# Unread bf16 products of 512 columns between TensorE's groups in the edge passes of a four-layer graph network

### Which function is being tuned?

```python
# layer 0, twice: attention over the 106250 edges, one way and back
a = leaky_relu(xt[row] @ att[:H] + et[col] @ att[H:], 0.2)
ex = exp(a - segment_max(a, col)[col]); alpha = ex / segment_sum(ex, col)[col]
eout = segment_sum((Binv[col] * stoich * alpha)[:, None] * xt[row], col)
nout = segment_sum((Dinv[row] * stoich * alpha)[:, None] * eout[col], row)
# layer 1: message passing
h = relu(concatenate([x[row], x[col]], -1) @ mW1 + mb1); agg = segment_sum(h @ mW2 + mb2, col)
# layer 2: gated MLP messages, GELU, LayerNorm, segment_sum by edge_dst
# layer 3, twice: attention with 4 heads
e = leaky_relu(e_src[src] + e_dst[dst], 0.2); ex = exp(e - segment_max(e, dst)[dst])
out = segment_sum(h[src] * (ex / denom[dst])[:, :, None], dst)
```

### Which lines change?

A helper issues `n` products of 512 bf16 columns (an identity as weights, the same identity repeated as moving data) into a part of PSUM that nothing reads. It is called between PE's parts of a turn: three times 2 in `a`, twice 2 in `b`, twice 3 in `f`, twice 4 in `c`, three times 4 in `e`; `d` is left as it was. All else is the same.

```diff
+        def busy_pe(pe, out_, n):
+            for _ in range(n):
+                pe.matmul(out_, identb[:, 0:out_.shape[0]], identb.unsqueeze(1).broadcast_to([128, 4, 128]), start=True, stop=True)
# a_pe
                     t.then_inc(S.pt, 1)
+                busy_pe(pe, PS[:, 2, :], 2)
                 if f := turn(j, u, 7):
...
                     mm.then_inc(S.ag, 1)
+                busy_pe(pe, PS[:, 2, :], 2)
                 if f := turn(j, u, 2):
...
                     t.then_inc(S.xt, 1)
+                busy_pe(pe, PS[:, 2, :], 2)
                 if f := turn(j, u, 4):
# b_pe
                     bits_pe(pe, 1, *f, bTBt, 6, 2)
+                busy_pe(pe, PS[64:128, 6, :], 2)
                 if f := turn(j, u, 5):
                     sum_pe(pe, at, *f, bOH, bR, AGb, 2)
...
                     mm.then_inc(S.sv, 1)
+                busy_pe(pe, PS[64:128, 6, :], 2)
                 if f := turn(j, u, 1):
                     turn_pe(pe, at, *f, bOH, f[1] % 2, 2)
# f_pe
                     k_pe(pe, *f)
+                busy_pe(pe, PS[64:128, 6, :], 3)
                 if f := turn(j, u, 4):
                     sum_pe(pe, at, f[0], f[1] % 4, fSTo, bR, AGb, 2)
+                busy_pe(pe, PS[64:128, 6, :], 3)
# c_pe
+                busy_pe(pe, PS[:, 0, :], 4)
                 if f := turn(j, u, 3):
                     sum_pe(pe, at, f[0], f[1] % 4, cSTo, cR, AGb, 2)
+                busy_pe(pe, PS[:, 0, :], 4)
# e_pe
                     mm.then_inc(S.s2, 1)
+                busy_pe(pe, PS[64:128, 4, :], 4)
                 if f := turn(j, u, 1, NO, UO):
                     spread(*f, 2)
...
                     t.then_inc(S.pt, 1)
+                busy_pe(pe, PS[64:128, 4, :], 4)
                 if f := turn(j, u, 1, NO, UO):
                     spread(*f, 3)
+                busy_pe(pe, PS[64:128, 4, :], 4)
```

### What does the profiler show before the change?

The page is one execution under the profiler, slowest core; times in us unless marked ns, Lnnn a source line. Parts: engine busy times, 40 slices in busy tenths (PEclk is TensorE's granted clock), DMA queues, the critical chain, the costliest instruction groups (busy, mean ns, idle before and its releaser), DMA issues. The chain is left out here.

```text
span 12061.4 us, 191958 instructions
## 1 busy us (share of the span) xinstructions
PE 8893.7 (74%) x51661; PEld 7244.5 (60%) x51661; DVE 8210.1 (68%) x30197; ACT 5136.7 (43%) x14885; POOL 7865.3 (65%) x7887
## 2 busy tenths in 40 slices
PE   7797777788885877766663555699998677767776
PEld 5676777677774777644543544577776345435454
DVE  7665888744445777755554222389999688878888
ACT  3454444333332444322221111256665466646665
POOL 2333777666664777677773777378885577747775
PEclk7776777755555777666556677799999666656665
DMA  1112222245552222277872444233332444434443
GB/s 16 7 19 40 54 54 54 61 120 118 117 117 69 54 54 54 72 201 203 204 193 74 131 131 132 80 91 88 88 88 73 118 135 133 134 107 133 135 134 114
DMA packets 612550, 1206.43 MB, mean 100 GB/s; under 512 B 185426, under 2 KB 298544, under 8 KB 610992
## 3 DMA queue, kind: packets, MB, share of 16 engines
q0 software_dynamic: 282368, 575.57, 22.5%
q1 hardware_dynamic: 288768, 523.78, 13.7%
q10 hardware_dynamic: 40368, 94.82, 2.0%
HBM read 958.79 MB, written 234.74 MB: 99 GB/s over the span
## 5 line engine op out<-in xcount | busy, mean ns | idle before, releaser
L585 POOL DMA_INDIRECT WK<-tab,IDX x4640 | 4552.0, 981 | 1892.3 <-issue 1343.3
L1383 POOL DMA_INDIRECT B<-tab,IDX x1856 | 1773.0, 955 | 857.0 <-issue 505.4
L897 PE MATMUL PS<-WK 128*128 128x129 f32 x5568 | 1163.5, 373 | 578.5 <-ACT WK L1129 502.9
L897 PEld LDWEIGHTS PS<-WK 128*128 128x128 f32 x5568 | 990.0, 267 | 785.8 <-ACT WK L1129 555.9
L1402 DVE TENSOR_REDUCE WK<-PS 128x4 f32<-128x1024 f32 x928 | 1130.8, 1219 | 198.0 <-PE PS L1528 196.0
L1513 ACT ACTIVATE B<-B 128x33 f32<-128x33 f32 x5568 | 1211.1, 308 | 7.9
L585 POOL DMA_INDIRECT H<-tab,IDX x928 | 902.2, 972 | 347.3 <-issue 256.1
L816 ACT ACTIVATE WK<-WK 128x128 f32<-128x128 f32 x1856 | 592.7, 390 | 1243.1 <-DMA WK<-tab,IDX 1232.2
L1561 PEld LDWEIGHTS PS<-B,H 128*128 128x128 f32 x3712 | 818.5, 329 | 289.8 <-issue 283.9
L1561 PE MATMUL PS<-B,H 128*128 128x132 f32 x3712 | 879.5, 430 | 93.7 <-DVE ACC L1415 93.6
L1528 PE MATMUL PS<-B 27*128 27x512 bf16 x1856 | 738.3, 510 | 140.1 <-DVE WK L1402 134.7
(11 more groups left out here) (426 smaller groups left out, 20673.2 us busy)
## 6 DMA issues: line engine op xcount, KB each, us to landing
H<-onehots SPq DMA_DIRECT2D x232, 768.0 KB
B<-onehots SPq DMA_DIRECT2D x232, 384.0 KB
onehots<-B ACTq DMA_DIRECT2D x232, 384.0 KB
WK<-onehots SPq DMA_DIRECT2D x232, 384.0 KB
WK<-tab,IDX POOLq DMA_INDIRECT x4640
onehots<-WK SPq DMA_DIRECT2D x232, 256.0 KB
onehots<-B SPq DMA_DIRECT2D x232, 128.0 KB
B<-tab,IDX POOLq DMA_INDIRECT x1856
```

The costliest lines, as they stand in the source:

```text
L585: po.indirect_dma_start(out=G[:, g % n, k, :], out_offset=None, in_=table, in_offset=bass.IndirectOffsetOnAxis(ap=IDX[:, idx, t:t + 1], ax ...
L897: mm = pe.matmul(AG(r, k // 2), OH[:, r, k, :], R[:, r % 2, k, 0:129], start=k % 2 == 0, stop=k % 2 == 1)
L1383: po.indirect_dma_start(out=eG[:, g % 4, k, :], out_offset=None, in_=tab[TW3], in_offset=bass.IndirectOffsetOnAxis(ap=IDX[:, o, t:t + 1], ...
```

### How long did it take before?

| | before |
|---|---|
| median of 3 runs | 12068.51 us |
| the profiled execution | 12063.08 us, span 12061.4 us |
| PE busy | 8893.7 us (74%) |
| PE weight load busy | 7244.5 us (60%) |
| VectorE busy | 8210.1 us (68%) |
| ScalarE busy | 5136.7 us (43%) |
| GpSimd busy | 7865.3 us (65%) |
| mean granted TensorE clock | 0.69 |

### Did it help?

New time over old: 1.0025, so close to no change.

The kernel with the change takes 12085.59 us (median of 42 runs, 12053.48 to 12124.15), the kernel before 12056.05 us over as many (12014.45 to 12086.02): a ratio of 1.0025, 95% interval 1.0019 to 1.0031. The granted clock of TensorE did rise, from 0.69 to 0.87 over the whole span, and the time went up by 30 us.

The account below looks back on a forecast made before the run. The prediction took GpSimd's gather issue to pace the first and message passes and PE at clock 0.50 the second; gains of 160 us there and about 40 in layer 3 gave 12068 - 200 = 11870 us, range 11780 to 12230.

Parts of the forecast that it names:

- Layer 3, the step that failed: In layer 3's attention passes (`e`): the change gains part of their 3%, about 40 us of 2,300.
- a 3% gap to GpSimd's rate: In layer 3's attention passes (`e`): 10.5 us per eight tiles against 10.2 at the first pass's rate.
- The second pass: In `b`: a higher clock cuts PE's time per group below GpSimd's 5.1 us, gaining 0.7 us x 232 = 160 us.
- GpSimd's pace: In `b`: GpSimd's 5.1 us per group, the first pass's rate, sets the pace once PE takes 4.8 us.
- PE's side of the sum: In `b` at full clock: own work about 3.2 us per group, 0.75 waiting, four products at 0.21, together 4.8 us.
- The first, third, fourth and message passes: These have room for the products: 3.9 us of PE per group, less at full clock, plus 1.3 in the first pass.
- The other side: In `b`: clock stays 0.50, four products cost 1.7 us per group, some 300 us, time about 12350 us; slower 0.27.
- The prediction's own price: On PE: a 512-column bf16 product takes about 0.40 us at a clock near 0.6; estimated 0.21 at 1.00, 0.43 at 0.50.

### Why was the prediction wrong?

The prediction said 11870 us (11780 to 12230, faster with 0.62): a gain of 160 us in the second pass (`b`), 40 us in layer 3's two passes (`e`), nothing elsewhere. The measured median, 12085.59 us, lies inside the range and on the other side of the kernel before, by 0.25%.

The main cause of the outcome: the products in layer 3's two passes cost about 146 us, more than those in the second pass gain. Without them alone the kernel took 11939.18 us instead of 12085.59. With products in the second pass alone it took 11934.10 us. The kernel before, run beside these two, took 12049.79.

**Layer 3, the step that failed.** The prediction booked part of a 3% gap to GpSimd's rate as a gain, and never priced the twelve products per turn against what the clock would give back, though it had done this sum for the second pass. The rows of 9700 to 10300 us have it. In these passes GpSimd makes eight gathers per turn of the loop, so there are 57.0 turns before (456 gathers) and about 53.8 after (430). All of PE's own groups together were 512.8 us before, 9.0 us per turn, and are 368.8 us after, 6.9 us: the clock gave back 2.1 us. The twelve products are 208.5 us, 3.9 us per turn. (Neighbouring groups overlap, so these sums exceed PE's busy time, which rose from 8.2 to 9.7 us per turn.) PE idled 2.3 us per turn before (469 us busy of 600), but not all of that can be filled in a fixed order of work: with the change it still idles 1.5 us, and the turn grew from 10.5 to 11.2 us. Moving all twelve to where PE waits for the gather took 69 us of the 146 off (49 by the two passes in the traces); the larger part stayed even there, at a clock of 0.81 and with PE busy for 90% of the pass. That points to PE's time and not its order, though no other order was run. That the part taken off comes from better filled waits rests on PE's wait for gathers, which went from 46.0 us to 0.0 in 600 us.

**The second pass, right in its mechanism, too large.** It was predicted that the clock would rise and hand the pace to GpSimd, for 0.7 us per group and 160 us in all; it gained 98 us, 0.4 us per group (5.74 to 5.32). The mis-sized term is GpSimd's pace. The sum took it from the first pass, 5.1 us per group. In the second pass with products a gather takes 1.02 us (948 us for 927 of them) against 0.95 us in the message pass (228 us for 240), and with 0.3 us between gathers that is 5.3 us per group; the fourth pass (`f`), which writes one-hot matrices at the same time as the second does, had this same pace before and after. The median gather is 0.95 us in all of these passes: the mean rises through single longer ones, 35 of 151 at 1.0 us or more from 2700 to 2900 us of the change against none of 160 in the message pass. What makes them longer stays open. PE's side of the sum was good: for the full clock it said 3.2 us of own work per group, and in the run with eight products, at a clock of 1.00, PE's own products add up to 3.15 us per group (340.4 us for 108 groups; a little less where they overlap). The added products, estimated at 0.21 us each, took 0.26 us there by the same count (226.9 us for 864).

**That the clock is the cause** is shown by two runs that differ only in the columns of the added products. Four products of 32 columns in the same places left the clock at 0.50 and made the pass 120 us longer (1452 us), and PE's summing products stayed at 442 ns; with 512 columns the clock was 0.88, the same products took 315 ns and the pass was 96 us shorter (1236). With eight of 512 columns the clock was 1.00 and over 40% of the gain was lost again (1278 us): 4.8 us in which PE was busy and 0.75 us of waiting for ScalarE's copy make 5.55 us a group, over GpSimd's 5.3.

**The first, third, fourth and message passes** were predicted to stay, and did (1187 and 1181 us, 1193 and 1200, 1233 and 1234, 1164 and 1164, before and after; the third took 1200 us without any products in it too), although their clocks rose from 0.76, 0.72, 0.60 and 0.71 to 0.95, 0.95, 0.88 and 0.94. GpSimd's issue sets their pace.

**The other side** was named as the second pass staying at 0.50, for 12350 us. That was the wrong place: the danger lay in layer 3, where twelve products had to fit into a turn. The prediction's own price, 0.40 us a product at a clock near 0.6, was read there, and twelve of them are 4.8 us against 2.3 us in which PE idled.

The Trainium skill, "TensorE: Matmul & The Clock Gate", Part 1, says that the throttled state is the default and that "activity releases the throttle". The traces agree with that much: the granted clock of the second pass was 0.50 before, and 0.88 and 1.00 with four and eight more products of 512 columns. They also show that a profile's busy share doesn't tell the clock: in the second pass PE was busy for 87% of 1333 us at a clock of 0.50, and with eight products for 87% of 1278 us at 1.00.

### What carries over to other kernels?

In this kernel filler work on TensorE (products that nobody reads) paid only in a pass where TensorE set the pace at a low granted clock, and where what the clock gave back per turn (2.0 us in the second pass, 2.1 us in layer 3) was more than the fillers' own time (1.4 us and 3.9 us). Idle time of TensorE was no sure room for them: in layer 3 it idled 2.3 us per turn, more than the 1.8 us by which the fillers outweighed the gain, and the turn still grew from 10.5 to 11.2 us. Do this sum for each pass by itself and leave the fillers out where another engine's issue sets the pace. Start with the fewest that lift the clock, put them where TensorE waits anyway, and try one pass at a time: here one pass alone held all of the gain (11934.10 us against 12049.79).

### What did the runs show of the hardware?

- A product of 32 columns was not free. Four of them per group added 120 us to 232 groups at a clock of 0.50, 0.13 us each, where PE set the pace.
- The granted clock of the second pass was 0.50 with four extra products of 32 columns per group, 0.88 with four of 512 and 1.00 with eight of 512, at PE busy shares of 88%, 83% and 87%.
- In layer 3 four products of 512 columns per turn raised the clock by 0.02 (0.61 to 0.63), twelve to 0.81 or 0.82.
- The issue of an indirect gather isn't of one length: 0.95 us in the message pass, 1.02 us in the mean of the second pass once it ran at GpSimd's pace, with a median of 0.95 us and up to 1.47 us for a single one.
